# Graph attention kernel: four heads of v weighted by GpSimd instead of VectorE, and the expansion one-hot built by a two-operand compare

### What does this kernel compute?

```python
q = (h @ Wq).reshape(n, H, DK)          # k and v likewise
e = jnp.einsum('ehd,ehd->eh', k[src], q[dst]) / np.sqrt(DK)
m = jax.ops.segment_max(e, dst, num_segments=n)
ex = jnp.exp(e - m[dst])
z = jax.ops.segment_sum(ex, dst, num_segments=n)
attn = ex / z[dst]
a = jax.ops.segment_sum(attn[:, :, None] * v[src], dst, num_segments=n)
o = a.reshape(n, DM) @ Wo
x = _layernorm(h + o, ln1_g, ln1_b)
f = jax.nn.relu(x @ W1 + b1) @ W2 + b2
y = _layernorm(x + f, ln2_g, ln2_b)     # then x = _layernorm(x + y)
```

### Which lines change?

The VectorE instruction that multiplies heads 0 to 3 of v by their weights is gone; GpSimd has the same multiplication on the same 128x520 elements, in its own program order: at the head of each turn of its loop, ahead of the batch's one-hot of the open node and of the two gathers for three double steps on. TensorE's wait before the matmuls on v, and ScalarE's before it overwrites the weights, are now on GpSimd's semaphore. ScalarE's four heads stay as they are (`HEADS - W_ACT` is 4, as `W_DVE` was). The one-hot for the expansion, built on VectorE for two double steps at a time, compares two tensor operands (`iota_col` broadcast along its row) where it compared a tensor with a per-partition scalar.

```diff
--- before.py
+++ after.py
@@ -38,7 +38,7 @@
 EPS = 1e-5
 SCALE = DK ** -0.5
 SUM_DVE = 4
-W_DVE = 4
+W_ACT = 4
 
 assert STEPS % G == 0 and ROWS <= P
 
@@ -399,7 +399,7 @@
         s_w, s_wT, s_wts, s_fe = (sem(n) for n in ("weights_ready", "weights_transposed", "weights_copied", "rescale_exponential"))
         s_am = sem("open_node_onehot_ready")
         s_sel, s_F, s_resc = sem("rescale_operands_ready"), sem("rescale_factors_done"), sem("block_rescaled")
-        s_oht, s_wd, s_wa = (sem(n) for n in ("scatter_onehot_ready", "vector_heads_weighted", "scalar_heads_weighted"))
+        s_oht, s_wp, s_wa = (sem(n) for n in ("scatter_onehot_ready", "pool_heads_weighted", "scalar_heads_weighted"))
         s_pv, s_acc = sem("step_summed"), sem("step_added")
         s_late = sem("late_weights_in")
 
@@ -489,6 +489,14 @@
                 for s in range(LEAD):
                     gathers(s)
                 for it in range(STEPS + LAG):
+                    u = it - LAG
+                    if u >= 0:
+                        j = 2 * u % J
+                        wait(pool, s_wts, u // G + 1)
+                        vp = v_at(u)[:, :, 0:HEADS - W_ACT, :]
+                        wp = wts[:, u // G % 2, :].rearrange("p (h j) -> p j h", h=HEADS)[:, j:j + 2, 0:HEADS - W_ACT]
+                        nc.gpsimd.tensor_tensor(vp, vp, wp.unsqueeze(3).to_broadcast([P, 2, HEADS - W_ACT, DZ]),
+                                                ALU.mult).then_inc(s_wp, 1)
                     b = stage(it, 1)
                     if b is not None:
                         open_node(b)
@@ -549,7 +557,7 @@
                         nc.tensor.transpose(ps_w[0:1, P - 1:P - 1 + ROWS], Gm[0:ROWS, 0:1], ident[0:ROWS, 0:ROWS]).then_inc(s_endT, 1)
                     if u >= 0:
                         wait(pe, s_oht, u + 1)
-                        wait(pe, s_wd, u + 1)
+                        wait(pe, s_wp, u + 1)
                         wait(pe, s_wa, u + 1)
                         wait(pe, s_acc, u)
                         vv = v_at(u)
@@ -569,14 +577,14 @@
                         wait(act, s_wts, u // G + 1)
                         vv = v_at(u)
                         for i in range(2):
-                            for h in range(W_DVE, HEADS):
+                            for h in range(HEADS - W_ACT, HEADS):
                                 ins = nc.scalar.activation(vv[:, i, h, :], vv[:, i, h, :], ACT.Copy,
                                                            scale=wts[:, u // G % 2, h * J + j + i:h * J + j + i + 1])
                         ins.then_inc(s_wa, 1)
                     b = stage(it, 2)
                     if b is not None:
                         wait(act, s_wT, b + 1)
-                        wait(act, s_wd, G * (b - 1))
+                        wait(act, s_wp, G * (b - 1))
                         wait(act, s_wa, G * (b - 1))
                         nc.scalar.activation(wts[:, b % 2, :], ps_w[:, wt_at:wt_at + ROWS], ACT.Copy).then_inc(s_wts, 1)
                     if s < STEPS:
@@ -607,8 +615,8 @@
                     c = s // 2
                     wait(dve, s_loc[c % 2], 16 * (c // 2 + 1))
                     wait(dve, s_qx, s - OH + 2)
-                    v.tensor_scalar(oh[:, s % OH:s % OH + 2].rearrange("p s a w -> p (s a w)"), locb[:, c % 2],
-                                    iota_col[:, 0:1], None, ALU.is_equal).then_inc(s_oh, 2)
+                    v.tensor_tensor(oh[:, s % OH:s % OH + 2].rearrange("p s a w -> p (s a w)"), locb[:, c % 2],
+                                    iota_col[:, 0:1].to_broadcast([P, 2 * TE]), ALU.is_equal).then_inc(s_oh, 2)
 
                 def turned_onehot(u):
                     wait(dve, s_pv, u - 1)
@@ -710,12 +718,6 @@
                     b = stage(it, 2)
                     if b is not None:
                         factors(b)
-                    if 0 <= u < STEPS:
-                        j = 2 * u % J
-                        wait(dve, s_wts, u // G + 1)
-                        vd = v_at(u)[:, :, 0:W_DVE, :]
-                        wd = wts[:, u // G % 2, :].rearrange("p (h j) -> p j h", h=HEADS)[:, j:j + 2, 0:W_DVE]
-                        v.tensor_tensor(vd, vd, wd.unsqueeze(3).to_broadcast([P, 2, W_DVE, DZ]), ALU.mult).then_inc(s_wd, 1)
                     if 0 <= r < STEPS:
                         if r % 8 == 0:
                             blk = load8(dve, regs, blk_steps, r)
```

### What did one profiled run look like?

One profiled execution on the slowest core, in us unless ns is written; L12 is line 12 of the kernel. 1 busy time (PEld: TensorE's weight loads), 2 busy tenths in 40 slices (PEclk: granted clock), 3 DMA queues, 4 the chain that ended last, 5 costly groups with the idle time before them and its releaser, 6 DMA issues. The chain is left out here.

```text
span 2925.4 us, 46063 instructions
## 1 busy us (share of the span) xinstructions
PE 2634.8 (90%) x9132; PEld 1512.2 (52%) x9132; DVE 2323.8 (79%) x4683; ACT 2034.7 (70%) x11420; POOL 1259.7 (43%) x1193
## 2 busy tenths in 40 slices
PE   9999999788888888888888888888888887999997
PEld 4444444355555555555555555555555555555554
DVE  3000000699999999999999999999999997799997
ACT  1111111688998998998998998998998997444443
POOL 1000000555555555555555555555555552466555
PEclk9999999999999999999999999999999999999999
DMA  4242221777777777777777777778777774233332
GB/s 143 83 94 77 79 76 69 254 234 231 232 233 232 231 245 231 234 233 230 233 237 238 232 235 230 231 237 241 232 235 228 233 236 155 76 93 94 93 97 75
DMA packets 230592, 541.22 MB, mean 185 GB/s; under 512 B 58851, under 2 KB 94820, under 8 KB 230350
## 3 DMA queue, kind: packets, MB, share of 16 engines
q0 software_dynamic: 127040, 415.93, 44.8%
q1 hardware_dynamic: 102158, 120.64, 14.9%
q10 hardware_dynamic: 1152, 2.10, 0.2%
HBM read 548.67 MB, written 40.54 MB: 201 GB/s over the span
## 5 line engine op out<-in xcount | busy, mean ns | idle before, releaser
L478 POOL DMA_INDIRECT ring<-kv_tab,idx x880 | 942.6, 1071 | 1387.7 <-PE ps_a L558 757.3
L558 PE MATMUL ps_a<-ring,oht 128*128 128x260 f32 x3520 | 869.7, 390 | 233.1 <-DVE R L695 230.7
L590 ACT ACTIVATE ring<-ring 128x64 f32<-128x64 f32 x3520 | 843.9, 243 | 144.6 <-DVE ring L622 144.4
L558 PEld LDWEIGHTS ps_a<-ring,oht 128*128 128x128 f32 x3520 | 645.2, 190 | 563.4 <-issue 484.9
L573 ACT ACTIVATE ring<-ring,wts 128x65 f32<-128x65 f32 x3520 | 885.6, 337 | 0.0
L509 PE MATMUL ps_qx<-R,oh 128*128 x1760 | 851.8, 607 | 14.1 <-DVE oh L610 9.5
L590 ACT ACTIVATION_READ_ACCUMULATOR ring<-ring 128x1 f32 x3520 | 666.7, 189 | 0.0
L622 DVE TENSOR_TENSOR ring<-ps_qx,ring 128x1024 f32<-128x1024 f32 x440 | 530.5, 1206 | 9.0 <-PE ps_qx L509 5.0
L509 PEld LDWEIGHTS ps_qx<-R,oh 128*128 128x128 f32 x1760 | 308.2, 191 | 253.8 <-issue 233.4
L610 DVE TENSOR_SCALAR oh<-locb,iota_col 128x512 f32<-128x512 bf16 x220 | 103.9, 472 | 327.6 <-DMA locb<-loc_d 326.7
L695 DVE SCALAR_TENSOR_TENSOR R<-R,keep_t,ps_a 128x520 f32 x440 | 329.0, 748 | 24.8 <-PE ps_a L558 11.3
(11 more groups left out here) (136 smaller groups left out, 2371.4 us busy)
## 6 DMA issues: line engine op xcount, KB each, us to landing
locb<-loc_d SPq DMA_DIRECT2D x220, 128.0 KB, 4.1
kv_tab<-ring SPq DMA_DIRECT2D x49, 516.0 KB, 2.7
ring<-in_x SPq DMA_DIRECT2D x98, 256.0 KB, 2.7
ring<-kv_tab,idx POOLq DMA_INDIRECT x880, 5.4
ring<-in_xt SPq DMA_DIRECT2D x49, 256.0 KB, 2.6
out<-ring SPq DMA_DIRECT2D x48, 256.0 KB, 3.0
masks<-row_d SPq DMA_DIRECT2D x704, 10.1 KB
resrow<-res_d SPq DMA_DIRECT2D x176, 0.3 KB
```

What stands on the lines that cost most here:

```text
L478: pool.indirect_dma_start(out=row_at(n), out_offset=None, in_=kv_tab, in_offset=bass.IndirectOffsetOnAxis(ap=idx[:, b % 3, n % J:n % J + 1 ...
L558: ins = nc.tensor.matmul(ps_a[:, n, 0:W // 2], oht[:, u % 2, i, :], vv[:, i, 4 * n:4 * n + 4, :].rearrange("p h d -> p (h d)"), start=(i = ...
L590: ins = nc.scalar.activation(prod, prod, ACT.Copy, accum_out=est[:, s // G % 2, h, j + i:j + i + 1])
```

### How long did it take before?

| | |
|---|---|
| time, median of 3 | 2923.97 us (2923.93 to 2927.92) |
| the profiled execution | 2927.14 us, span 2925.4 us, mean granted TensorE clock 0.992 |
| busy TensorE (PE) / VectorE (DVE) | 2634.8 us (90%) / 2323.8 us (79%) |
| busy ScalarE (ACT) / GpSimd (POOL) | 2034.7 us (70%) / 1259.7 us (43%) |
| PE idle before the matmuls on v (L558) | 233.1 us, of it 230.7 us ended by DVE's add (L695) |
| POOL idle before the gathers (L478) | 1387.7 us, of it 757.3 us ended by PE L558 |

### What did the forecast say?

VectorE bounds the edge stage at 4.38 us per double step; it falls to 3.72, leaving GpSimd the bound at 4.0 plus 0.15 to 0.2 interference, about 4.18; 0.20 less times 440 is 88 us: 2836 us, range 2775 to 2910.

### What happened to the run time?

The edit cost 8.2% of the run time.

| | before | after |
|---|---|---|
| time, median | 2924.79 us (2923.93 to 2927.92) | 3162.22 us (3154.18 to 3177.26) |
| ratio, 95% interval | | 1.082 (1.077 to 1.086) |
| the profiled execution's span | 2925.4 us | 3155.9 us |
| busy DVE / POOL | 2323.8 / 1259.7 us | 2476.0 / 1729.8 us |
| mean granted TensorE clock | 0.992 | 0.977 |

What follows compares the result with a forecast made beforehand.

Steps and rivals of the forecast that it cites:

- the charge for interference: Edge stage: 0.15 to 0.2 us per double step because VectorE's compares and GpSimd's multiplication, both reading SBUF, meet in each.
- VectorE bounds the stage, and the multiplication lies on its path: Edge stage: VectorE busy 1765.9 of 1802 us (98%); nothing on it waits before the multiplication that goes.
- The gain that was expected: Edge stage: double step falls to about 4.18 us, 0.20 less, times 440, 88 us.
- The multiplication's removal, 0.68 us per double step: Edge stage: moving the multiplication takes 0.683 us per double step off VectorE's 4.30.
- The compare's new form, 0.10 us per double step: Expansion one-hot on VectorE: two-operand compare of 512 elements takes about 0.68 us instead of 0.472, 0.10 more per double step.
- GpSimd as the new bound at 4.0 us: Edge stage, per double step: 2.26 us gathers and open-node compares, 0.33 gaps, 1.3 multiplication, some 0.1 new gaps.
- The way to the other side: GpSimd's multiplication costs 1.7 us, delaying gathers and matmuls on v; double step 4.5 us, about 2975 us; slower 0.14.

### Why was the prediction wrong?

**Forecast 2836 us (2775 to 2910), faster; measured 3162 us, slower by 8%. The main cause: while GpSimd's multiplication is under way, and from up to 0.7 us before its reported start, VectorE's instructions with two inputs in SBUF stand still. That held up VectorE for 0.81 us per double step, more than the 0.68 us that the move took off it.** The 0.81 are summed from the groups over 440 double steps: the expansion one-hot 112 us (1185 ns against 676 undisturbed), the maxima 103 (1517 against 348), the turned one-hot 86 (609 against 414), the scans and a subtraction 55; together 355 us. With a memset of like length (0.98 us) in the multiplication's place, which reads nothing (and leaves these heads of v zero), the kernel took 2784 us: 378 us less than the changed kernel.

**The step that failed** is the charge for interference. The prediction added 0.15 to 0.2 us per double step to GpSimd's 4.0 us, and nothing to VectorE's 3.72 us, which it took to have room. Measured: 0.81 us, and on VectorE, which stayed the bound (busy 4.66 us of 4.93 per double step). With 0.81 us added VectorE would need 4.53 us, more than the 4.38 of a double step before. The charge was read from mean durations in the last stage of the kernel before; that the compares and the multiplication meet in each double step was said, but not what one meeting costs. From 1000 to 2000 us of the changed kernel 141 instructions were held beside 203 multiplications, 1.17 us each. The trace before could have given the price of one. There the last stage's scalar operation on 512 elements (L999) takes 539 ns when it is shortest and 1454 in the median, and one that writes 8 elements a row (L958) ends in 47 of 49 cases just when a GpSimd operation ends, as here:

```profile
L999 DVE TENSOR_SCALAR ring<-ring,Fm x49: 539/1454/1461, 2525.7 to 2917.8; 128x512 f32<-128x512 f32 x49
```
```profile
2603.21 1.06 DVE L958 TENSOR_SCALAR Xe<-R 128x8 f32 x1
```
```profile
2602.97 1.27 POOL L915 TENSOR_TENSOR ring<-ring 128x512 f32<-128x512 f32 x1
```

The shortest L958 takes 161 ns, its median 1060. So the typical meeting costs about 0.9 us there, for a small instruction as for a large one: the held one waits for the end of GpSimd's. Beyond this price three things were missed:

- *The stretch is longer than the instruction.* The multiplication stood directly behind a gather with its waits long met, and VectorE was held already while the gather ran. Measured: 95 of 96 two-input instructions that started 0.7 to 0.05 us ahead were held. With a tiny memset before the multiplication and a wait for it, 0 of 116 were, and the kernel took 2870 us. With the same memset and no wait 115 of 116 were, and it took 3181 us. What these two differ in is when GpSimd could take the multiplication up. That it takes a shared access to SBUF at that point is the reading which all these runs fit; no row shows the access itself. The Trainium skill, "SBUF — State Buffer", section "Who interferes with whom", says that VectorE instructions with two SBUF inputs and GpSimd ones that read SBUF exclude each other, and that the order of issue decides who waits. This case agrees with both: the held instructions have two SBUF inputs, and with the wait 35 multiplications in 1000 us ran long behind a compare that had started first. This case adds that GpSimd's turn began up to 0.7 us before the reported start.
- *All two-input instructions count, not just the compares.* The maxima, the scans and a subtraction, small as they are (0.29 to 0.42 us), were held up to 1.6 us at a time and make 158 of the 355 us.
- *They lie on a chain.* Scans and maxima end waits of TensorE and ScalarE. TensorE's matmul waited 39.7 us per 1000 for a scan where it had not waited before, and VectorE's own idle time went from 0.09 to 0.27 us per double step, some 80 us in all. How much of the 80 us is this chain's is not shown: in the memset kernel, where nothing is held and ScalarE is the bound, VectorE idles 0.20 us per double step too.

**VectorE bounds the stage, and the multiplication lies on its path**: right. The gain that was expected was there to be had: 2784 us with the memset.

**The multiplication's removal, 0.68 us per double step**: slightly too much. Neighbouring instructions overlap in the records (the next starts up to 0.1 us before the last ends), so one that goes takes its overlap with it. Per double step the durations on VectorE add up to 0.54 us more than its busy time before and to 0.41 more in the memset kernel. There VectorE fills 3.86 us per double step against the forecast 3.72.

**The compare's new form, 0.10 us per double step**: right. Alone it made the kernel 49 us slower (2974 us, 1.016), with the compare at 0.68 us. It didn't buy freedom from the waits: with the old form beside GpSimd's multiplication the kernel took 3137 us, 26 us less than with the new, and the compare 0.99 us against 1.19. The same section of the Trainium skill says that `tensor_scalar` can enter two-port modes, in which VectorE contends with GpSimd. The 0.99 us beside the multiplication, 0.47 without it, agree; the mode itself stands in no row.

**GpSimd as the new bound at 4.0 us**: wrong. GpSimd multiplied in 1.08 us rather than 1.3 and was busy 68% of the edge stage. In the memset kernel, without interference, the fullest engine is ScalarE, busy 97% at 4.07 us per double step, near the 3.95 that the prediction gave it.

**The way to the other side** named the right outcome for another reason: a multiplication of 1.7 us that delays the gathers. The multiplication was short, and with a memset nearly as long in its place the kernel was 5% faster than before the change. That way to a loss did not occur.

The sum by what was measured, over 440 double steps: 301 us off, 45 for the compare's form, 355 held, some 60 for the overlap that the removal doesn't bring, some 80 of new idle time: 239 us more, of 237 measured. The last two are differences of busy shares and take up what the others leave. One rival within them is untested: the granted TensorE clock was lower (0.98 in the edge stage, 1.00 before), and TensorE was busy 3.98 us per double step rather than 3.86. That bounds its part at 0.12 us per double step, on an engine that stood idle 19% of the stage.

### What carries over to other kernels?

Before work moves from a full VectorE to GpSimd, list every VectorE instruction with two inputs in SBUF (and scalar compares like the one here, which took 0.47 us where the two-operand form took 0.68), small ones on chains included, and price the move by how many of them start in the stretch that GpSimd's instruction holds; instructions that read one input from PSUM, and reductions, went free here (0 held of 105). Where the GpSimd instruction stands behind a gather with its waits already met, a tiny GpSimd instruction and a wait for it before it cut the held stretch: here that turned 3162 us into 2870, and a loss of 8% into a gain of 1.9%. To tell such holding from GpSimd's time, put a memset of like length in its place.

### What did the runs show of the hardware?

- VectorE's instructions with two SBUF inputs were held from 0.7 us before the reported start of a GpSimd multiplication, directly behind a gather (95 of 96 that started 0.7 to 0.05 us ahead) or with a tiny memset between (115 of 116). When the multiplication had to wait for that memset, none was held ahead of its start (0 of 116).
- A scalar compare of 512 bf16 elements (0.47 us alone) is held by GpSimd's multiplication as well: 0.99 us on average.
- A GpSimd memset of 0.98 us held none of the two-input instructions (one-hots 418 and 678 ns; 1 of 253 instructions beside it was longer, by 0.1 us).
- The waiting went both ways: where the multiplication had to wait for the tiny memset, 40 of 235 multiplications took over 1.15 us, up to 1.74, and 35 of these had a VectorE compare under way at their start.
- GpSimd multiplied 128x520 float32 elements by a broadcast operand in 1.076 us; its 128x512 operations of the last stage, with two full operands, took 1.27 to 1.28 us.
- In the changed kernel the mean granted TensorE clock was 0.977 (0.992 before), in an edge stage where TensorE was busy 81% rather than 88%.
